# Two-layer graph attention on eight cores: eight heads in place of ten transposed by VectorE with moves, four in place of two by TensorE

**Profiler page.** How to read it: one execution, slowest core, us unless ns; L and a number is a source line. 1 busy time by engine, 2 the same in 40 slices (tenths; PEclk the granted TensorE clock), 3 DMA queues, 4 the chain that set the end, 5 groups by cost and what they waited for, 6 DMA issues and landing times.

```text
span 230.8 us, 5572 instructions; the slowest of 8 cores (227.2 to 230.8 us)
## 1 busy us (share of the span) xinstructions
PE 195.0 (84%) x1712; PEld 161.7 (70%) x1712; DVE 181.7 (79%) x570; ACT 175.6 (76%) x532; POOL 178.5 (77%) x180
## 2 busy tenths in 40 slices
PE   0494895998988999899989889899989996699863
PEld 0394894885786878687868669877977685359553
DVE  2457689999999899989998899989997996243211
ACT  2726979986989798979987896989698959646620
POOL 2117988889899999999999698889894989928230
PEclk9999998599999999999999999999999999569977
DMA  6997013896999547965479229931993089600101
GB/s 158 276 262 226 15 40 111 216 251 149 141 215 241 138 117 173 246 147 132 92 224 233 51 55 240 224 78 40 241 245 72 19 208 255 206 4 0 68 3 68
DMA packets 16926, 33.93 MB, mean 147 GB/s; under 512 B 3072, under 2 KB 11520, under 8 KB 16896
## 3 DMA queue, kind: packets, MB, share of 16 engines
q1 hardware_dynamic: 16896, 33.57, 57.3%
HBM read 8.13 MB, written 1.57 MB: 42 GB/s over the span
## 4 chain that ended last, share of the span: by engine, by line
POOL 50%; issue 23%; DVE 8%; PE 6%; DMA 6%; ACT 3%; SPq 3%; POOLq 1%; ACTq 0%; DVEq 0%
POOL half L425 19%; POOL half L434 10%; POOL headsT_low L460 7%; DMA moved<-w0o 6%; POOL guard L438 6%; POOL rows L473 4%; PE misc_bank L1077 4%; DVE neg L762 2%; DVE blocks L783 2%; PE misc_bank L1033 2%; ACT prob L582 2%; POOL inv_dev L406 2%; POOL shift L411 1%; DVE rowsT_low L718 1%; POOL share L449 1%
## 5 line engine op out<-in xcount | busy, mean ns | idle before, releaser
L582 ACT ACTIVATE prob<-neg,guard 128x256 f32<-128x256 f32 x192 | 95.0, 499 | 2.5 <-DVE blocks L783 2.5
L762 DVE CUSTOM_DVE_ANT_0 neg<-score_bank,bias 128x256 f32<-128x256 f32 x192 | 69.7, 415 | 3.3 <-PE score_bank L897 3.2
L425 POOL TENSOR_TENSOR half<-neg 128x512 f32<-128x512 f32 x48 | 61.4, 1287 | 13.0 <-DVE guard L762 12.0
L783 DVE STREAM_TRANSPOSE blocks<-prob 128x1024 f32<-128x1024 f32 x35 | 41.8, 1224 | 1.1 <-DMA moved<-blocks 1.1
L582 ACT ACTIVATION_READ_ACCUMULATOR prob<-neg,guard 128x1 f32 x192 | 36.8, 192 | 0.0
L434 POOL TENSOR_TENSOR half<-half 128x512 f32<-128x512 f32 x24 | 31.9, 1328 | 1.9
L897 PE MATMUL score_bank<-qk 32*128 32x256 f32 (+1 forms) x408 | 29.2, 324 | 2.8 <-DVE guard L762 2.8
L897 PEld LDWEIGHTS score_bank<-qk 32*128 32x128 f32 (+1 forms) x408 | 21.1, 194 | 10.6 <-issue 4.4
L640 ACT ACTIVATE qk<-misc_bank 128x512 fp32r<-128x512 f32 x24 | 14.2, 592 | 13.5 <-PE misc_bank L1033 13.1
L956 PE MATMUL values_bank<-moved,values 128*32 128x256 f32 x280 | 22.6, 411 | 1.4 <-DMA moved<-blocks 1.4
L730 DVE TENSOR_TENSOR qk<-misc_bank,qk 128x512 fp32r<-128x512 f32 x24 | 16.5, 687 | 8.8 <-ACT qk L640 8.8
(11 more groups left out here) (97 smaller groups left out, 558.9 us busy)
## 6 DMA issues: line engine op xcount, KB each, us to landing
moved<-blocks SPq DMA_DIRECT2D x112, 160.0 KB, 3.4
qk<-qk SPq DMA_DIRECT2D x28, 128.0 KB, 2.4
qk<-qk SPq DMA_DIRECT2D x28, 64.0 KB, 2.1
rows<-x SPq DMA_DIRECT2D x4, 384.0 KB, 11.7
out<-rows SPq DMA_DIRECT2D x4, 384.0 KB, 3.3
bias<-adj SPq DMA_DIRECT2D x4, 256.0 KB, 11.9
neg<-w0q SPq DMA_DIRECT2D x1, 576.0 KB, 6.6
prob<-w0k SPq DMA_DIRECT2D x1, 576.0 KB, 8.1
```

The source lines that it names most:

```text
L425: nc.gpsimd.tensor_tensor(half[:, step % GROUP:step % GROUP + PAIR, :, :], n[:, :, :, 0:N // 2], n[:, :, :, N // 2:N], ALU.add).then_inc(h ...
L582: nc.scalar.activation(prob[:, (u.k * HEADS + step) % PROB, q, :], neg[:, step % NEG, q, :], ACT.Exp, scale=-1.0, bias=guard[u.k % 2][:, g ...
L762: nc.vector.tensor_tensor_reduce(out=neg[:, step % NEG, q, :], in0=score_bank[step % GROUP][:, q * N:(q + 1) * N], in1=bias[u.t][:, q, :], ...
L783: nc.vector.transpose(blocks[:, :, pair * n:(pair + 1) * n].rearrange("p a (b i) -> p b a i", i=HEAD), prob[:, at:at + PAIR, :, :].rearran ...
```

**Timings so far.**

| | us |
|---|---|
| median of 3 runs (lowest to highest) | 233.65 (232.73 to 234.36) |
| the profiled execution | 232.6 |
| its span on the slowest core (the cores: 227.2 to 230.8) | 230.8 |
| busy: TensorE matmul, VectorE, GpSimd, ScalarE | 195.0, 181.7, 178.5, 175.6 |

**Task.**

```python
def layer(x, bias, Wq, Wk, Wv, bv, Wo, bo):              # x: (32, 256, 384)
    h = maximum(layernorm(x), 0)
    q = (h @ Wq.T).reshape(b, n, 12, 32)
    k = (h @ Wk.T).reshape(b, n, 12, 32)
    v = (h @ Wv.T + bv).reshape(b, n, 12, 32)
    a = einsum('bnhd,bmhd->bhnm', q, k) * 384 ** -0.5 + bias[:, None]
    a = where(all(a == 0, axis=-1)[..., None], -inf, a)
    p = nan_to_num(softmax(a, axis=-1))
    o = einsum('bhnm,bmhd->bnhd', p, v).reshape(b, n, 384)
    return x + o @ Wo.T + bo
```

**Modification.**

`MOVED` goes from 10 to 8: VectorE turns four pairs of heads in place of five, and the moves carry eight heads. Heads 8 and 9 join 10 and 11 on TensorE's way, with a bank for each of the four. ScalarE's list gets the copies of heads 8 and 9 and TensorE's list their transposes; VectorE's loses the fifth pair. The last unit goes as before.

```diff
--- before.py
+++ after.py
@@ -32,7 +32,7 @@
 GROUP = 4
 CORES = 8
 
-MOVED = 10
+MOVED = 8
 PARTS = 2
 PAIR = 2
 
@@ -40,7 +40,7 @@
 LOW = 2
 
 
-BANK_OF = {"rows": (2, 1), "qk": (0, 2, 1), "v": (0, 0), "out": (2, 0), "turn": (1, 2), "last": (2, 1), "share": (0, 0)}
+BANK_OF = {"rows": (2, 1), "qk": (0, 2, 1), "v": (0, 0), "out": (2, 0), "turn": (2, 1, 1, 2), "last": (2, 1), "share": (0, 0)}
 
 
 
@@ -681,7 +681,8 @@
                     (copy_last, late, 11), (exps, output, 6), (copy_last, output, 0), (copy_last, output, 1),
                     (exps, output, 7), (exps, output, 8), (copy_last, output, 2), (copy_share, late, 1),
                     (copy_last, output, 3), (heads_high, late, 0), (exps, output, 9),
-                    (copy_qk, attend, 2), (copy_beside, attend, 2), (weights_high, attend, 3), (heads_high, late, 1),
+                    (copy_qk, attend, 2), (copy_beside, attend, 2), (copy_probT, output, 8),
+                    (weights_high, attend, 3), (heads_high, late, 1), (copy_probT, output, 9),
                 ):
                     u = unit(role)
                     if u is not None and (stage not in (normalise, rows_high) or u.k > 0):
@@ -870,7 +871,7 @@
                     (negate_scores, attend, 8), (negate_scores, attend, 9), (scale_heads, output, 0),
                     (negate_scores, attend, 10), (turn_blocks, attend, 2), (negate_scores, attend, 11),
                     (copy_qk_low, project, 2), (scale_heads, output, 1), (turn_blocks, attend, 3),
-                    (turn_blocks, attend, 4), (add_value_bias, attend, 1), (negate_scores, project, 0),
+                    (add_value_bias, attend, 1), (negate_scores, project, 0),
                     (result, output, 0), (negate_scores, project, 1), (result, output, 1),
                     (negate_scores, project, 2), (negate_scores, project, 3), (find_share, attend, 0),
                     (add_value_bias, project, 0), (rows_low, norm, 0), (test_guard, attend, 0), (rows_low, norm, 1),
@@ -1104,7 +1105,8 @@
                     (scores, project, 2), (turn_last, project, 2), (weigh_values, attend, 0),
                     (spread_share, attend, 1), (turn_last, project, 3), (project_queries, norm, 2),
                     (project_keys, norm, 2), (turn_last, project, 4), (weigh_values, attend, 1),
-                    (project_v, project, 1), (scores, norm, 0), (turn_last, project, 5), (project_out, attend, 0),
+                    (project_v, project, 1), (transposes, project, 8), (scores, norm, 0), (turn_last, project, 5),
+                    (transposes, project, 9), (project_out, attend, 0),
                     (project_out, attend, 1), (turn_last, project, 6), (transpose_rows, ahead, 0),
                     (transposes, project, 10), (project_v, norm, 0), (turn_last, project, 7),
                     (transpose_rows, ahead, 1), (turn_last, project, 8), (turn_last, project, 9), (scores, norm, 1),
```

**Outcome.** Change in run time: +1.0%.

| | before | after |
|---|---|---|
| median of 20 runs each, us (lowest to highest) | 233.19 (231.28 to 235.72) | 235.64 (233.64 to 239.12) |
| after / before, 95% interval | | 1.0102 (1.007 to 1.0133) |
| profiled execution, us | 232.6 | 235.23 |
| spans of the eight cores, us | 227.2 to 230.8 | 230.3 to 233.4 |

A forecast was written before the change was run, and what follows sets the result against it. No engine has room at 24 us a unit, GpSimd least, with the chain of waits through it from 50 us; -1.2 - 0.9 + 1.2 = -0.9 us gives 232.8 us, range 228.5 to 238.5.

The forecast's parts named there:

- this very path: Copy of head 8 ahead of the last headsT_high, which GpSimd waits for: 0.2 us back in each of six units.
- the stall of ScalarE: At the copy of head 9, waiting for transposes behind 1.18 us of scores: ScalarE stalls about 1.4 us.
- ScalarE's slack over a whole unit: Where the copies of heads 8 and 9 stall ScalarE, it had 2 to 3.5 us of slack.
- The rival in the prediction: Copies delay headsT_low, project_out, exponentials by 0.8 us more in seven units: 238.4 us; slower by over 1% had 0.32.
- TensorE gain what VectorE lost in the second layer: Second layer, where VectorE and TensorE set the pace together: one loses 1.2 us, the other gains it.
- VectorE's relief: One block turn of 1.22 us less in seven units: wins about 1.2 us in first unit, 0.3 in three later.
- a gain of 1.2 us there: In the first unit, where VectorE carries the chain, about 1.2 us are won.
- the moves give little: Every move loses a fifth, but waits on moves come to a few us at most, so little is gained.

**Why the prediction was wrong.**

The prediction was a gain of 0.9 us, to 232.8 us; the kernel went from 233.19 to 235.64 us, inside the range of 228.5 to 238.5 but the other way. That it stayed in the range was luck: a gain at the end of the kernel, 4.4 us that no term stood for, hid more than half of what the rest lost.

**The main cause is one place in ScalarE's list.** The copy of head 8 was put ahead of the unit's last headsT_high, the high part of the heads' outputs, from which GpSimd makes headsT_low for the output projection. It waits 0.77 us for TensorE's transposes, headsT_high waits behind it, and GpSimd, which carries half of the chain of waits, stands idle for that headsT_high, 0.8 us in most units and 4.2 us over six of them. With the copy of head 8 put behind headsT_high and nothing else changed, the kernel took 0.9955 of the time before (0.9916 to 0.9993), against 1.0102 with the change: the whole loss was gone. The prediction named this very path and gave it 0.2 us in each of six units, 1.2 us in all. That step failed by its size: the stall of ScalarE was about as forecast (0.77 and 0.79 us for the two copies, against 1.4), but the prediction set it against ScalarE's slack over a whole unit (2 to 3.5 us), while what counted was the slack of one item, headsT_high, at one place. There it was next to none: GpSimd's first headsT_low ended at 93.41 us, and the headsT_high for the second, whose input was complete at 92.88 and which takes 0.41, would have been done by 93.3 and came at 94.15. The rival in the prediction, in which the copies delay GpSimd's headsT_low and others by 0.8 us more in each of seven units and the time is 238.4 us, came closer: the gap of 0.8 us is the one measured. It too left out what the end gave back.

A rule of the Trainium skill fits this: the page PSUM — Partial Sum Buffer, section Engine vs sequencer instructions, calls the queues of ScalarE, VectorE and GpSimd "strict FIFO"; the trace agrees, as headsT_high started at 93.74 us, behind the waiting copy, though its input from VectorE was complete at 92.88 us. The page Perfetto Trace Analysis of the Trainium skill, section Optimization Strategy, has one look for gaps that repeat on the engine that should be saturated, and says that they can mean too little SBUF or PSUM for the next tile, in the number of buffers for one. The gap of 0.82 us repeated here on GpSimd, which was busy 24.27 of 26 us, but it came from the order of a list and went with it, with the buffers left as they were.

**The full account of the six steps after the first.** A step is the time from one unit's start of GpSimd's addition of the output bias to the next unit's, a median over the cores; eight units give seven steps. The six after the first took 139.38 us before and 143.52 after, 4.14 us more. With the copy of head 8 moved they took 141.06, so its place costs 2.46 us, twice the 1.2 us of the prediction; GpSimd's gap was 4.2 us, but once it is closed other waits set the pace. With the copy of head 9 moved to ScalarE's next round as well, 140.56: another 0.50 us. The remaining 1.18 us fit TensorE's added work: its added transposes alone, put into the kernel before, lengthened the six steps by 1.26 us. With the copy of head 8 moved, the chain of waits on the slowest core ran through TensorE up to about 166 us of 232, so that TensorE then sets the pace is shown for a part of the units. The prediction had TensorE gain what VectorE lost in the second layer and called that even. It wasn't: with both copies out of the way, steps there still went from 23.55 to 23.99 us.

**VectorE's relief was worth nothing in the steps.** The prediction took 1.2 us for it in the first unit and 0.3 us in three others. With the relieved turn put back into an unused tile, the six steps took 143.47 us against 143.52 without it, and the first step 24.90 against 24.81. The whole kernel took 1.0158 of the time before (1.013 to 1.0187) with the turn put back and 1.0102 (1.007 to 1.0133) without it, so a small worth outside of the steps is not excluded. VectorE was busy 25.07 of 26 us before, more than GpSimd (24.64), but the chain of waits ran through GpSimd, as the prediction said; relieved, it waited 18.8 us for the output projection where it had waited 9.5.

**The first unit went the wrong way.** The prediction had a gain of 1.2 us there; the step lost 2.1 us (22.70 to 24.81). The copy of head 9 waits for transposes that stand behind scores: ScalarE stalled 1.08 to 2.32 us on the eight cores, most where TensorE's granted clock had fallen to 0.50, and VectorE 1.53 to 2.77 us for the exponential behind the copy. TensorE's transposes without the copies left that step at 22.70 us, so the copies do it. Moving the copy of head 9 later left the step at 24.21 us on its own, and at 24.56 together with the other move, where cores differ by up to 1.9 us: then TensorE waits 2.10 to 2.59 us for the bank which that copy empties. Which place would free this step was not tried.

**The end was missing from the sum.** From GpSimd's last addition of the output bias to the end, the kernel took 28.75 us before and 24.30 after, a gain of 4.4 us that hid more than half of the loss. The prediction was right that the moves give little: moves of eight heads in the kernel before gave 0.9993 of the time (0.996 to 1.0026) and an end of 28.35 us. What differs at the end is TensorE's clock. On the slowest core before, the granted clock fell to 0.50 (1.2 GHz) at about 195 us, and 32 products with the values behind that took 3.64 us; after, at 1.00 (2.4 GHz), they took 1.93 us. They took longer than 1.93 us on all eight cores before and on one after. With TensorE's added transposes alone, and with the shorter moves alone, four cores of sixteen took 1.93 us, and their ends were 24.9 to 25.2 us; so about 3.6 of the 4.4 us, as an estimate from these ends, are the clock's. TensorE's added transposes alone brought the median end to 26.60 us, half of the way. Why the clock stays up on some cores with them, and what brings the other half, is open: VectorE's relief doesn't bring all of it, as the end was 25.44 us with the turn put back.

Also open is why both copies moved (1.0015 of before) are no faster than one (0.9955), though their six steps are 0.5 us shorter. Their end was 25.63 us against 24.32 and their start 39.47 against 38.12 in one profiled execution each, and the intervals overlap a little.

**What to carry to other kernels.**

Where several engines are each busy nine tenths of the time, weigh a moved piece of work by the item that it stands in front of, not by the slack of its engine: ask who waits for the next thing in that list, and how soon. Put a copy that has to wait for another engine behind whatever the engine that sets the pace still needs. Take work from an engine only if the chain of waits runs through it; here the fall of a high busy share alone (25.07 to 23.15 of 26 us) brought nothing in the steps.

**What the runs showed of the hardware that was not expected.**

TensorE's clock moved about as much time as the place of the copy. The granted clock fell to 0.50 in the first unit, before the change from about 39 to 45 us (core 7, after a wait of 2.77 us on TensorE) and after it from 39 to 49 us (core 0, after waits of 0.92 and 1.18 us). In the kernel before it fell again, from about 195 to 205 us (core 7, after a wait of 1.46 us). 16 products of the scores then took 1.80 us in place of 1.18, and 32 products with the values 3.64 in place of 1.93. That last wait alone does not explain the fall: the kernel after has one of 1.43 us at the same place (core 1), and its clock stayed at 1.00. What does is not shown. More transposes on TensorE, with all else as before, lengthened the six steps by 1.26 us and shortened the end, in the median of the cores, by 2.15 us.
